# Chunk inverses stored to HBM by groups of four tiles, and queries kept in SBUF, in a delta-rule and mixture-of-experts block

### Which function is being tuned?

```python
q = l2norm(heads(silu(t @ Wq))); k = l2norm(heads(silu(t @ Wk)))
v = heads(silu(t @ Wv));         beta = sigmoid(t @ Wb)
def step(S, inp):                     # one chunk of 16 tokens, every batch and head
    qi, ki, vi, bi = inp
    T = eye + where(strict, bi[..., :, None] * (ki @ ki.T), 0.0)
    U = solve_triangular(T, bi[..., None] * (vi - ki @ S), lower=True)
    O = qi @ S + where(incl, qi @ ki.T, 0.0) @ U
    return S + ki.T @ U, O
x = x + out + t                       # out = O @ Wo, then LayerNorm, gate scores,
for j in range(8):                    # top-2 softmax gates comb
    y = y + comb[:, j] * (gelu(xf @ w_fc[j].T + b_fc[j]) @ w_proj[j].T + b_proj[j])
```

### What does the change do?

Groups of four inverses through HBM, queries in the up weights' space.

Inverses: `load_inverse` copied one tile's inverses from the lane layout to the ring with four transfers inside SBUF. Now `store_inverse` writes a group of four tiles to HBM with four transfers, and `load_inverse` reads one tile back with one. The copies of tiles 0 to 2 leave batches 6 and 7; the store of group 0 stands in batch 5; the loads of tiles 0 and 1 (inverse, keys with values, scores) move from batch 5 (inverses: 6) to batch 7. In the scan a tile's inverses are loaded three tiles ahead instead of four.

Queries: they stay in the space of `w_up[0]`, one piece per batch; their stores, loads and semaphores go.

Smaller moves: the elimination steps per tile (`LATER`), the expert loads one tile earlier, and the order of the last two weight conversions.

```diff
-LATER = {0: (30, 34), 1: (34, 37), 2: (37, 40), 3: (40, 44), 4: (44, 49), 5: (49, 51), 6: (51, 55), 7: (55, 57), 8: (57, 60)}
+LATER = {0: (30, 34), 1: (34, 37), 2: (37, 40), 3: (40, 44), 4: (44, 47), 5: (47, 51), 6: (51, 53), 7: (53, 58), 8: (58, 60)}
...
-        qt = [sbb(f"qt{v}", [128, H, D]) for v in range(DEEP)]
+        qw = [w_up[0][:, b, :].bitcast(f32).rearrange("p (t h d) -> p t h d", t=2, h=H) for b in range(B)]
...
+        def store_inverse(eng, q):
+
+            eng.wait_ge(inverted[q], 2 * (CH - 1))
+            for g in range(HS):
+                eng.dma_start(d_m[4 * q:4 * q + 4, :, :].rearrange("t (c i) w -> (t c) i w", i=CH)
+                              [:, :, g * LH * CH:(g + 1) * LH * CH],
+                              lane_m[q][LP * g:LP * g + LP, :, :, :].rearrange("p i h j -> p i (h j)")).then_inc(st_m[q], 16)
+
         def load_inverse(eng, c):
 
-            at = c % (NT // QT) * B
-            for g in range(HS):
-                eng.dma_start(mtc[c % RING][:, g * LH:(g + 1) * LH, :].rearrange("p h j -> p (h j)"),
-                              lane_m[c // (NT // QT)][LP * g + at:LP * g + at + B, :, :, :]
-                              .rearrange("p i h j -> p i (h j)")).then_inc(ld_m[c % RING], 16)
+            eng.wait_ge(st_m[c // QT], 16 * HS)
+            eng.dma_start(mtc[c % RING][:, :, :].rearrange("p h j -> p (h j)"), d_m[c, :, :]).then_inc(ld_m[c % RING], 16)
...
-                        sp.wait_ge(q_in, b + 1)
-                        sp.dma_start(d_q[2 * b:2 * b + 2, :, :].rearrange("t p c -> p t c"),
-                                     qw[b % 3][:, :, :, :].rearrange("p t h d -> p t (h d)")).then_inc(st_q[b % 3], 16)
...
                         if b == 5:
+                            store_inverse(sp, 0)
+                        if b == 7:
                             for c in range(DEEP):
+                                load_inverse(sp, c)
                                 load_kv(sp, c)
-                                load_q(sp, c)
                                 load_p(sp, c)
-                        if b == 6:
-                            sp.wait_ge(inverted[0], 2 * (CH - 1))
-                            load_inverse(sp, 0)
-                            load_inverse(sp, 1)
-                        if b == 7:
-                            load_inverse(sp, 2)
                         store_scores(b, 1)
...
                         load_kv(sp, c)
-                        sp.wait_ge(qx_done, c - DEEP + 1)
-                        load_q(sp, c)
-
+
+                    store_inverse(sp, 1)
+                    inverse_in(2)
                     kv_q_in(2)
                     inverse_in(3)
                     for c in range(NC - 2):
...
-                        if c + 4 < NC:
-                            if c + 4 in (2 * QT, 3 * QT):
-                                sp.wait_ge(inverted[(c + 4) // QT], 2 * (CH - 1))
-                            inverse_in(c + 4)
+                        if c and c + 3 < NC:
+                            inverse_in(c + 3)
+                        if c in (4, 8):
+                            store_inverse(sp, c // QT + 1)
...
-                        elif c % 2 == 1 and c >= 5:
-                            expert_in(pool, (c - 1) // 2)
+                        elif c % 2 == 0 and c >= 4:
+                            expert_in(pool, c // 2)
...
+                    expert_low(NC - 2)
                     o_low(NC - 1)
-                    expert_low(NC - 2)
                     expert_low(NC - 1)
...
                         if c:
                             expert_high(c - 1)
+                        if c == NC - 1:
+                            expert_high(c)
...
                     o_high(NC - 1)
-                    expert_high(NC - 1)
```

More of the change, by code:

```diff
@@ L90, in program @@
         d_pt = dram("d_pt", (NT, TP, 2 * C))
-        d_q = dram("d_q", (NT, TP, C))
+        d_m = dram("d_m", (NT, TP, C))
         d_x = dram("d_x", (TP, NT, 2 * C), f16)
@@ L159, in program @@
         kvt = [sbb(f"kvt{v}", [128, H, 2 * D]) for v in range(DEEP)]
-        qt = [sbb(f"qt{v}", [128, H, D]) for v in range(DEEP)]
+        qw = [w_up[0][:, b, :].bitcast(f32).rearrange("p (t h d) -> p t h d", t=2, h=H) for b in range(B)]
         pt = [sbb(f"pt{v}", [128, H, 2 * CH]) for v in range(DEEP)]
-        ld_kv, ld_q, ld_p = ([ctx.enter_context(nc.semaphore(f"{n}{v}")) for v in range(DEEP)]
-                             for n in ("ld_kv", "ld_q", "ld_p"))
+        ld_kv, ld_p = ([ctx.enter_context(nc.semaphore(f"{n}{v}")) for v in range(DEEP)]
+                             for n in ("ld_kv", "ld_p"))
         ld_m = [ctx.enter_context(nc.semaphore(f"ld_m{v}")) for v in range(RING)]
         end_n, end_p = (ctx.enter_context(nc.semaphore(n)) for n in ("end_n", "end_p"))
-        ln_ld, inverted = ([ctx.enter_context(nc.semaphore(f"{n}{q}")) for q in range(QT)] for n in ("ln_ld", "inverted"))
+        ln_ld, inverted, st_m = ([ctx.enter_context(nc.semaphore(f"{n}{q}")) for q in range(QT)] for n in ("ln_ld", "inverted", "st_m"))
         lanes_in = [half[:, first:last, :].rearrange("p e n -> p (e n)")[:, 0:4 * LH * CH * CH].bitcast(f32)
@@ L179, in load_lanes @@
                               [:, :, g * LH * CH:(g + 1) * LH * CH]).then_inc(ln_ld[q], 16)
-        def load_inverse(eng, c):
-            at = c % (NT // QT) * B
-            for g in range(HS):
-                eng.dma_start(mtc[c % RING][:, g * LH:(g + 1) * LH, :].rearrange("p h j -> p (h j)"),
-                              lane_m[c // (NT // QT)][LP * g + at:LP * g + at + B, :, :, :]
-                              .rearrange("p i h j -> p i (h j)")).then_inc(ld_m[c % RING], 16)
+        def store_inverse(eng, q):
[4 more added lines that the diff above has]
+                              lane_m[q][LP * g:LP * g + LP, :, :, :].rearrange("p i h j -> p i (h j)")).then_inc(st_m[q], 16)
+        def load_inverse(eng, c):
+            eng.wait_ge(st_m[c // QT], 16 * HS)
+            eng.dma_start(mtc[c % RING][:, :, :].rearrange("p h j -> p (h j)"), d_m[c, :, :]).then_inc(ld_m[c % RING], 16)
         def load_kv(eng, c):
             eng.dma_start(kvt[c % DEEP][:, :, :].rearrange("p h d -> p (h d)"), d_kv[c, :, :]).then_inc(ld_kv[c % DEEP], 16)
-        def load_q(eng, c):
-            eng.dma_start(qt[c % DEEP][:, :, :].rearrange("p h d -> p (h d)"), d_q[c, :, :]).then_inc(ld_q[c % DEEP], 16)
         def load_p(eng, c):
@@ L277, in program @@
             kvw = [sbm(f"kvw{u}", [128, 2, H, 2 * D]) for u in range(3)]
-            qw = [sbm(f"qw{u}", [128, 2, H, D]) for u in range(3)]
             qn = [sbm(f"qn{u}", [128, 2, H, 2 * D]) for u in range(2)]
@@ L301, in program @@
             st_n, st_pt = sem2("st_n"), sem2("st_pt")
-            st_kv, st_q = ([sem(f"{name}{u}") for u in range(3)] for name in ("st_kv", "st_q"))
+            st_kv = [sem(f"st_kv{u}") for u in range(3)]
             pads = sem("pads")
@@ L359, in _ @@
                         sp.wait_ge(st_kv[u], 16 * len(range(u, B, 3)))
-                        sp.wait_ge(st_q[u], 16 * len(range(u, B, 3)))
                     for u in range(2):
@@ L390, in dense_q @@
                         pool.wait_ge(kn_done, b + 1)
-                        nc.gpsimd.tensor_copy(qw[b % 3][:, :, :, :], qn[b % 2][:, :, :, 0:D]).then_inc(q_in, 1)
+                        nc.gpsimd.tensor_copy(qw[b][:, :, :, :], qn[b % 2][:, :, :, 0:D]).then_inc(q_in, 1)
                     pool.wait_ge(s_cst, 16)
@@ L432, in out_kvq @@
                             act.wait_ge(st_kv[u], 16 * (b // 3))
-                            act.wait_ge(st_q[u], 16 * (b // 3))
                             act.wait_ge(kT_filled, 2 * b - 4)
@@ L437, in out_kvq @@
                         act.wait_ge(qb_done, 2 * b + j + 1)
-                        nc.scalar.activation(qw[u][:, j, :, :].rearrange("p h d -> p (h d)"),
+                        nc.scalar.activation(qw[b][:, j, :, :].rearrange("p h d -> p (h d)"),
                                              ps[:, 3, 0:C], ACT.Silu, scale=1.0 / WSCALE)
@@ L450, in squares @@
                         nc.scalar.activation(sqw[b % 2][:, :, 0:H, :], kvw[b % 3][:, :, :, 0:D], ACT.Square)
-                        nc.scalar.activation(sqw[b % 2][:, :, H:2 * H, :], qw[b % 3][:, :, :, :], ACT.Square)\
+                        nc.scalar.activation(sqw[b % 2][:, :, H:2 * H, :], qw[b][:, :, :, :], ACT.Square)\
                             .then_inc(sq_done, 1)
@@ L581, in norm @@
                             dve.wait_ge(q_in, b - 1)
-                        nc.vector.tensor_tensor(qn[u][:, :, :, 0:D], qw[b % 3][:, :, :, :],
+                        nc.vector.tensor_tensor(qn[u][:, :, :, 0:D], qw[b][:, :, :, :],
                                                 rnw[u][:, :, H:2 * H].unsqueeze(3).broadcast_to([128, 2, H, D]), ALU.mult)\
@@ L893, in spread_m @@
                         u, v = c % 2, c % RING
```

(13 more changed lines are left out.)

### What did one profiled run look like?

The page is one execution under the profiler, slowest core; times in us unless marked ns, Lnnn a source line. Parts: engine busy times, 40 slices in busy tenths (PEclk is TensorE's granted clock), DMA queues, the critical chain, the costliest instruction groups (busy, mean ns, idle before and its releaser), DMA issues. The chain is left out here.

```text
span 450.3 us, 19804 instructions
## 1 busy us (share of the span) xinstructions
PE 339.6 (75%) x8080; PEld 279.6 (62%) x8080; DVE 272.2 (60%) x656; ACT 182.2 (40%) x442; POOL 250.6 (56%) x369
## 2 busy tenths in 40 slices
PE   0879987534876899799762811699999999999940
PEld 0558765423765777677542611489897888978830
DVE  5779888912123566467656779355676656666540
ACT  3567664632233684787632700123122232222400
POOL 3021398735975799755604500718677777766451
PEclk9989998665556999899955555599999999999985
DMA  7015445654837478887601330334556655665430
GB/s 227 1 54 182 134 151 152 198 149 125 229 84 173 126 200 234 245 259 231 194 7 32 112 144 1 97 114 55 129 139 146 150 111 125 150 151 132 82 36 9
DMA packets 54191, 59.31 MB, mean 132 GB/s; under 512 B 22207, under 2 KB 48349, under 8 KB 53871
## 3 DMA queue, kind: packets, MB, share of 16 engines
q1 hardware_dynamic: 43249, 36.61, 26.9%
q0 software_dynamic: 10288, 20.06, 20.4%
q10 hardware_dynamic: 592, 1.77, 1.3%
HBM read 30.05 MB, written 16.45 MB: 103 GB/s over the span
## 5 line engine op out<-in xcount | busy, mean ns | idle before, releaser
L1723 POOL DMA_INDIRECT out<-yo,give x39 | 66.2, 1697 | 43.0 <-DMA out<-yo,give 24.0
L1707 POOL DMA_INDIRECT row<-d_x,take x39 | 39.2, 1006 | 35.8 <-POOLq L1268 24.2
L1583 PE MATMUL ps<-xs,w_up 128*128 128x256 f16 x384 | 56.8, 277 | 2.1 <-ACT hw L1653 1.6
L1642 ACT ACTIVATE xb<-xs 64x256 f16<-64x256 f16 (+1 forms) x23 | 8.8, 384 | 102.2 <-DVE xs L1664 102.2
L850 POOL TENSOR_SCALAR kx<-kvt,cst 128x192 f32<-128x192 f32 x32 | 32.7, 1033 | 28.0 <-PE ps L1137 16.0
L1583 PEld LDWEIGHTS ps<-xs,w_up 128*128 x384 | 37.3, 98 | 11.0 <-issue 3.9
L1692 DVE TENSOR_TENSOR hl<-hw,hh 128x512 f16<-128x512 f32 (+1 forms) x69 | 42.8, 620 | 2.4
L1700 DVE TENSOR_SCALAR yo<-ps,slot_gate 128x192 f32<-128x192 f32 x39 | 14.8, 414 | 38.9 <-PE ps L1607 38.9
L1653 ACT ACTIVATE hw<-ps 128x512 f32<-128x512 f32 (+1 forms) x69 | 31.4, 515 | 5.3 <-PE ps L1583 5.3
L1607 PE MATMUL ps<-pjh,hh 128*128 x192 | 31.7, 247 | 0.0
L1607 PE MATMUL ps<-pjh,hl 128*128 x192 | 31.5, 246 | 0.0
(11 more groups left out here) (251 smaller groups left out, 945.7 us busy)
## 6 DMA issues: line engine op xcount, KB each, us to landing
own_up<-w_up SPq DMA_DIRECT2D x28, 192.0 KB
pjs<-wproj POOLq DMA_DIRECT2D x7, 576.0 KB, 7.4
d_kv<-kvw SPq DMA_DIRECT2D x8, 384.0 KB, 4.0
d_pt<-w_up SPq DMA_DIRECT2D x16, 192.0 KB, 2.0
kvt<-d_kv SPq DMA_DIRECT2D x16, 192.0 KB, 4.3
pt<-d_pt SPq DMA_DIRECT2D x16, 192.0 KB, 3.9
x_sb<-wfc POOLq DMA_DIRECT2D x8, 384.0 KB, 5.2
fcs<-wfc POOLq DMA_DIRECT2D x6, 384.0 KB
```

The costliest lines, as they stand in the source:

```text
L1583: last = nc.tensor.matmul(ps[:, NP * u + m // 2, (m % 2) * n:(m % 2 + 1) * n], w[k][:, m * 128:(m + 1) * 128], x, start=(k == 0), stop=(k ...
L1707: nc.gpsimd.indirect_dma_start(row[s % RB][:, half, :], None, d_x.rearrange("p t c -> (p t) c"), bass.IndirectOffsetOnAxis(ap=take[:, at:a ...
L1723: nc.gpsimd.indirect_dma_start(out, bass.IndirectOffsetOnAxis(ap=give[:, at:at + 1], axis=0), yo[s % YB][:, half, :], None, compute_op=ALU ...
```

### What were the times without the change?

| what | value |
|---|---|
| median of three runs | 455.25 us (450.58 to 456.19) |
| profiled execution, own time | 452.09 us |
| profiled execution, span | 450.3 us |
| mean granted TensorE clock | 0.833 |
| busy share PE / DVE / POOL / ACT | 75% / 60% / 56% / 40% |

### What was predicted before the run?

The prediction took SyncE's queue to set the pace at the end of mixing and TensorE to limit the scan once its clock is up. Sum: 455 - 8.5 - 5 = 441.5 us; predicted 442 us, range 432 to 451.

### What happened to the run time?

New time over old: 1.0094, so slower.

The changed kernel took 460.04 us (median of 20 runs, 456.67 to 466.73), the kernel before 456.32 us (20 runs, 450.58 to 460.23). The ratio is 1.0094, with a 95% interval of 1.0062 to 1.0125: slower by nearly 1%, where 442 us had been forecast. Ratios here leave out executions in the disturbed state that the chip shows at times, so that they can differ a little from the quotient of the medians.

A forecast was written before the change was run, and what follows sets the result against it.

The forecast's parts named there:

- strongest way to slower: Scan: inverses three tiles ahead through HBM come late, 1.5 us for each of 16 tiles, 470 us; slower given chance 0.06.
- some 8.5 of the 10.22 us of waits at the end of mixing would go: End of mixing: moving the inverses' copies off SyncE's queue there removes some 8.5 of 10.22 us of waits.
- no reloaded queries save little: Scan: fewer queue issues and no reloaded queries save little where TensorE is the limit; no separate saving counted.
- the clock comes up some steps sooner, for 5 us: Scan: a shorter pause and fewer holes may raise TensorE's clock sooner; up to 7.5 us, taken as 5.

The follow-up runs named there:

- the steadiest kernel: The changed kernel with expert loads and elimination steps as before and inverses loaded four tiles ahead: 449.55 us, ratio 0.9879.

### Why was the prediction wrong?

**The main cause.** The prediction added up a shorter pause before the scan and a higher clock in it, and put at nothing two parts of the change that act inside the scan. It did not mention the new order of work on GpSimd (expert loads one tile earlier, and the elimination steps shifted to fit). It named the inverses' shorter lead, three tiles instead of four, only as its strongest way to slower. Together these two cost 10.5 us: with both put back, the changed kernel took 449.6 us instead of 460.0. With the order alone put back it took 453.1, with the lead alone 453.2. So in the changed kernel either of them costs some 3.5 us by itself, and both at once another 3.3 on top. The order put alone into the kernel before, which has the longer lead, made that slower by 10.2 us at the medians: 466.2 against 456.0, ratio 1.0176 (1.0100 to 1.0252); why it costs more there was not tested.

How the order does it: one tile earlier, the buffers that an expert's weights land in have not yet been converted, so GpSimd waits in its own queue, 34.2 us in the changed kernel against 8.7 before. The spread keys and the eliminations stand behind those waits. SyncE waits for the keys before it issues loads: 53.5 us in the changed kernel, 18.9 with the order alone put back, 15.1 before. So the inverses come late. The Trainium skill, TensorE: Matmul & The Clock Gate, section on architectural detail, says that GpSimd's queue is, for each of its cores, strictly first in, first out. The trace agrees: in the changed kernel the expert load waits 10.91 us until 150.87, the next elimination step follows the load at 153.65, the keys follow at 157.21, and SyncE issues the inverse of tile 7 at 159.67, for which VectorE has been waiting 3.00 us when it starts at 162.36.

**The sum, by a chain of kernels, each a step from the last.** Queries kept on the chip: 456.3 to 450.3 us. Inverses through HBM four tiles ahead, with the first loads and the last conversions moved: 449.6, which is within the spread. Three tiles ahead instead of four: 453.1. New order: 460.0. So minus 6.1, minus 0.7, plus 3.5, plus 7.0 make the measured plus 3.7. Taken the other way round, the order costs 3.6 and the shorter lead 6.9.

**That some 8.5 of the 10.22 us of waits at the end of mixing would go: right mechanism, oversized.** 7.4 us of these waits went, and the scan started 5.4 us sooner after the last scores (12.3 us against 17.7; 6.1 against a second profile of the kernel before). The six loads which SyncE issues from 97.06 on, before the last two stores (99.94), looked like the rest; put into an idle gap of the queue before the last batch, they gave some 2 us (460.0 to 458.0, with intervals that meet), but the way to the scan stayed at 12.1 us. And the gain hardly reached the total: with the order and the lead put back, the scan starts 4.5 us sooner after the last scores than with the queries alone, but the median times are 449.6 and 450.3 us. SyncE's waits of 11.8 us for the group stores to land, which the copies inside SBUF do not have, could be the place. But with the queries on the chip and the copies inside SBUF merely moved behind the stores, no group stores stand in the queue, and there too only 0.6 us came of a scan that started 2.3 us sooner. Where the gain goes stays open.

**That no reloaded queries save little: the loads were priced about right, the stores left out.** Keeping the queries on the chip was the best part of the change, 6.1 us (ratio 0.9875, 0.9831 to 0.9919). The prediction looked at the scan, where TensorE is the limit, and not at mixing. With the loads alone left out the kernel took 453.7 us, 2.6 less than before (ratio 0.9941, 0.9899 to 0.9983). Leaving out the stores as well gave the other 3.5. In mixing the queries' store waited in SyncE's queue for GpSimd's copy and held back the scores' store (57.06 instead of 51.48 us), whose landing VectorE needs; the scan started at 109.21 us with the stores and at 104.75 without, in one profile of each.

**That the clock comes up some steps sooner, for 5 us: wrong.** It reached its upper level (2.4 GHz) for more than a few us only some 40 us after the scan's start in both kernels, at about 146 us before and 144 after, and then fell again where the inverses were late: granted 0.63 and 0.52 in the stretches 158 to 172 and 172 to 186 us, with 430 and 401 matmuls, where the stretch 158 to 172 before had 665 at 1.00. From the scan's start to the end of its statistics it was low for 78 us, against 54 and 66 in two profiles before. I then suspected that such a hole costs more than itself. A single late inverse in the steadiest kernel did lower the clock to 0.57 behind it, but 6.7 us of added wait cost 5.0 us. The Trainium skill, TensorE: Matmul & The Clock Gate, section on HAM oscillation, says that waits for a DMA between bursts of matmuls can bring the clock down, so that the next burst starts at the lower one; the trace agrees with that (0.57 behind the 8.05 us wait, 0.88 without), while the total does not show a surcharge.

**The strongest way to slower: half of the cause, wrong in size.** Late inverses, three tiles ahead instead of four, were priced at 1.5 us for each of 16 tiles, 470 us. They did hold VectorE, five times, 12.3 us in all, and with four tiles ahead again and all else as changed the waits fell to 2.2 us and the time to 453.2. So the shorter lead was rightly suspected. But it cost 6.9 us beside the new order and 3.5 without it, and not 24. A load took 3.7 us at the median, near the 3.9 that had been assumed; mostly the loads were issued late, and one that took 6.0 us made the longest wait.

### What carries over to other kernels?

Price every move of a transfer's issue by what stands behind it in the same queue: an issue that waits for a buffer stops the computation behind it (GpSimd here) or the stores behind it (SyncE here), however little the transfer itself takes. Where a change has several parts, read the smallest one too: here two index shifts and one tile less of lead outweighed the part that gave the change its name. Where two such parts feed one wait, try them one at a time and together: here both at once cost 3.3 us more than the sum of the two. Parts that were set to fit each other are undone together, since half of a schedule can be worse than either: with four tiles ahead, expert loads put back without their elimination steps took 457.3 us, the new schedule whole 453.2, the old one whole 449.6.

### What did the runs show of the hardware?

The same elimination product on GpSimd took 0.55 us in one place and 2.38 or 2.42 us in another (128x180 and 128x189 elements per instruction), in kernels of either kind. In the 18 profiles 14 of the 540 products of the scan took over 1.8 us (2.0 to 2.4), and beside every one of the 14 VectorE was converting expert weights, all of whose inputs lie in SBUF; no shorter product lies beside the second of those conversions (`pjl`). The two conversions beside the product at 171.71 that took 2.38 us, in the changed kernel with expert loads and depth put back:

```profile
171.37 1.08 DVE L906 SCALAR_TENSOR_TENSOR w_up<-x_sb,w_up 64x768 f16<-64x768 f32 x1
172.37 1.34 DVE L909 SCALAR_TENSOR_TENSOR pjl<-pjs,pjh 128x1152 f16<-128x1152 f32 x1
```

No run moved the conversions away, so that they slow the product is likely but not shown.

For some 40 us after the scan's start (39 to 46 in the 18 profiles) the granted clock is mostly 0.50 in every kernel, though TensorE is busy for 9.58 of 12 us there (106 to 118 us before); no version that was tried shortened that stretch by more than a us or so.
